# A CIN recommendation tower on 8 cores: GpSimd's order of gathers, adds and pairs, the plan of group 3, and the sum of the last tile

## The chip, the cores and the metric

The kernel runs on the 8 NeuronCores of one Trainium2 chip, as one program on each core with an eighth of the batch (128 of 1024 samples). No core speaks to another. The metric is device time in microseconds of the slowest core.

## What is computed

Each sample has 39 ids; each id fetches a row of 16 numbers from its own table (`x0`, 39 fields x 16). Two "CIN" layers follow, with S = 128 outputs each, then three small dense layers.

```
def _cin_layer(x0, xk, W, b):
    out = jnp.einsum('bhd,bmd,shm->bsd', xk, x0, W) + b[None, :, None]
    return jax.nn.relu(out)

x1 = _cin_layer(x0, x0, W1, b1)
x2 = _cin_layer(x0, x1, W2, b2)
z = jnp.concatenate([x1.sum(axis=-1), x2.sum(axis=-1)], axis=-1)
h = jnp.concatenate([z, dense_ctx], axis=1)
h = jnp.maximum(h @ W_top1 + b_top1, 0.0)
h = jnp.maximum(h @ W_top2 + b_top2, 0.0)
y = h @ W_top3
```

## The kernel before

**Tiles and groups.** A tile is 128 columns (8 samples x 16 numbers). A core has 16 tiles (t = 0 to 15) in six groups (g = 0 to 5) that begin at tiles 0, 2, 4, 7, 10 and 13. Embedding rows, products and layer 1 are made for a whole group, layer 2 for a tile.

**A group's way in.** GpSimd issues the group's gathers (indirect DMAs, L361; 44 in all: 6, 6, 8, 8, 8, 8), each 117 rows. When all of a group have landed, SyncE writes them to DRAM three times over (`circle`, L330) and reads them back shifted (`pairs`, L340, and `near`, L341). Once these have landed, the products `pairs * near` (L281) are formed in three pieces, 0, 1 and 2, by VectorE for groups 0 and 1 and by GpSimd for groups 2 to 5. TensorE turns `near` into `x0` (`turn_x0`, L406, which waits for the same loads) and runs layer 1 over the products in seven chunks, 0 to 6 (`layer1`, L436). Chunks 0 to 2 need piece 0, 3 to 5 piece 1, and 6 piece 2. ScalarE and VectorE then make `x1_high` and `x1_low`, without which layer 2 of the group can't begin.

**Layer 2.** For each tile TensorE fills ten PSUM banks one after the other (0 to 9, ring of 5; three matmuls a bank, L460 to L462). ScalarE scales seven of them by `x0` into blocks of `scaled` (L549), VectorE multiplies banks 2, 5 and 8 and adds them to blocks 0, 2 and 4 (`macs`, L614). GpSimd adds some of the blocks together (`add_block`, L372: ("add", t, n) adds block n-1 to block n of tile t). VectorE reduces what is left to `x2_sum` in four quarters (`fold`, L631; 128x32 from 128 times blocks left), the first quarter one tile later, behind bank 5. ScalarE's relu and TensorE's `sum_rows` (L468) end the tile.

**What sets the order.** Each engine runs its instructions in program order. GpSimd's is written out in the list `POOL_WORK` (L82); ("hold",) is a wait for the first bank of layer 2. For TensorE, ScalarE and VectorE the tables `NEXT`, `DENSE` and `SPREAD` (L286 to L294) say behind which bank of which tile a group's x0, chunks and maps stand, counted from the group's first tile; `PLANS` (L295) gives group 1 `NEXT`, group 2 `DENSE` (all in the tile ahead of the group) and the others `SPREAD` (over the two tiles ahead). The small top weights (1.2 MB) are loaded on SyncE's queue behind group 3's pairs.

**The end.** Behind tile 15 TensorE starts the top layer (`top_x1`, L494 and L495), sums three blocks of tile 15 by matmuls with an identity (`sum_last`, L506), VectorE having added two of its blocks (`pair_last`, L640), and VectorE reduces the sum from PSUM (L646). Then come relu, `sum_rows`, the rest of the top layer, with a bias row (L526) ahead of the last of four matmuls (L528).

## Time and profile before

| what | us |
|---|---|
| median of 3 runs (lowest, highest) | 200.15 (199.77, 202.34) |
| the profiled execution, its own time | 200.26 |
| its span on the slowest core (core 1) | 198.4 |
| spans of the 8 cores | 182.2 to 198.4 |
| core 1: busy PE / DVE / ACT / POOL | 170.5 / 129.9 / 137.3 / 132.9 |

The profile is of one execution; a span runs from a core's first to its last instruction, 1.86 us less than the execution's time. PE is TensorE, DVE VectorE, ACT ScalarE, POOL GpSimd, and SP SyncE, which only issues DMAs. All times below are from the start of the core's span.

### The profile page before, as it was taken

Reading aid. Unit: us, or ns where it says so; the run is one execution under the profiler, and the core shown is the slowest. Engines: PE = TensorE matmul, PEld = TensorE weight load, DVE = VectorE, ACT = ScalarE, POOL = GpSimd, SP = SyncE. Lnnn points to the kernel's source line nnn. Section 1 sums busy time; section 2 is a strip of 40 time slices with the busy share of each in tenths; the row PEclk is TensorE's granted clock in tenths of the full one; section 3 lists DMA queues with packets and bytes.
Section 4 is the critical chain, followed back from the end, with each engine's and each line's share of the span. In section 5 each row is a group of like instructions: output and inputs, shape, how many; then the busy total and the mean of one; then the engine's idle time right before and its main releaser. Section 6 shows DMA issues by size and latency. Waiting matters only on the chain.

```text
span 198.4 us, 2588 instructions; the slowest of 8 cores (182.2 to 198.4 us)
## 1 busy us (share of the span) xinstructions
PE 170.5 (86%) x703; PEld 128.7 (65%) x703; DVE 129.9 (65%) x297; ACT 137.3 (69%) x477; POOL 132.9 (67%) x108
## 2 busy tenths in 40 slices
PE   0994579996009999999999999999999999999984
PEld 0783458774007866777776877776777768878661
DVE  0250818692082966799579977779965698898721
ACT  3114228962235956998779997799987799999520
POOL 4788007778859833988788898825998475768500
PEclk9999579999655999999999999999999999999999
DMA  4839353014925990000176000185000000000000
GB/s 98 227 96 244 102 118 70 8 8 101 175 48 104 195 238 24 0 2 6 26 140 144 5 0 5 26 175 109 0 0 0 0 0 5 2 0 0 0 0 0
DMA packets 11406, 12.41 MB, mean 63 GB/s; under 512 B 2699, under 2 KB 9851, under 8 KB 11392
## 3 DMA queue, kind: packets, MB, share of 16 engines
q1 hardware_dynamic: 9984, 11.92, 26.7%
q0 software_dynamic: 1408, 0.34, 2.1%
q8 instruction: 5, 0.08, 0.2%
q14 instruction: 9, 0.07, 0.2%
HBM read 11.67 MB, written 0.57 MB: 62 GB/s over the span
## 4 chain that ended last, share of the span: by engine, by line
PE 66%; ACT 10%; DVE 8%; another core or an unknown queue 7%; issue 4%; DMA 3%; SPq 1%; DVEq 0%; ACTq 0%
PE y_bank L460 17%; PE y_bank L462 15%; PE y_bank L461 15%; PE x_bank L436 12%; ACT scaled L549 7%; DMA w_parts<-in_w 3%; DVE scaled L614 2%; PE p_bank L468 2%; DVE x_sum L631 1%; PE y_bank L506 1%; DVE pairs L281 1%; ACT x_high L558 1%; ACT x_bank L555 1%; PE y_bank L528 1%
## 5 line engine op out<-in xcount | busy, mean ns | idle before, releaser
L549 ACT ACTIVATE scaled<-y_bank,x 128x128 f32<-128x128 f32 x432 | 122.7, 607 | 29.0 <-PE y_bank L462 22.7
L614 DVE SCALAR_TENSOR_TENSOR scaled<-y_bank,x,scaled 128x128 f32<-128x128 f32 x192 | 72.1, 446 | 37.5 <-PE y_bank L462 17.1
L460 PE MATMUL y_bank<-w_high,x_low 128*128 128x512 f32 (+1 forms) x160 | 73.7, 460 | 13.1 <-DVE x_low L657 13.1
L372 POOL TENSOR_TENSOR scaled<-scaled 128x512 f32<-128x512 f32 x46 | 59.5, 1295 | 24.2 <-DVE scaled L614 20.7
L462 PE MATMUL y_bank<-w_high,x_high 128*128 128x512 f32 (+1 forms) x160 | 63.2, 395 | 0.0
L461 PE MATMUL y_bank<-w_low,x_high 128*128 128x512 f32 (+1 forms) x160 | 63.2, 395 | 0.0
L361 POOL DMA_INDIRECT emb<-in_table,idx x44 | 47.1, 1070 | 22.1 <-PE y_bank L462 10.8
L460 PEld LDWEIGHTS y_bank<-w_high,x_low 128*128 128x128 f32 x160 | 30.7, 192 | 24.2 <-DVE x_low L657 14.0
L631 DVE TENSOR_REDUCE x_sum<-scaled 128x32 f32<-128x640 f32 (+4 forms) x60 | 40.5, 698 | 0.0
L461 PEld LDWEIGHTS y_bank<-w_low,x_high 128*128 128x128 f32 x160 | 30.9, 193 | 8.4
L462 PEld LDWEIGHTS y_bank<-w_high,x_high 128*128 128x128 f32 x160 | 30.7, 192 | 6.9
L436 PE MATMUL x_bank<-pairs,w_parts 117*128 117x384 f32 (+3 forms) x84 | 32.3, 491 | 2.9 <-DVE pairs L281 2.6
L281 POOL TENSOR_TENSOR pairs<-pairs,near 117x1152 f32<-117x1152 f32 (+1 forms) x12 | 25.2, 2126 | 4.8 <-DMA near<-circle 4.8
L436 PEld LDWEIGHTS x_bank<-pairs,w_parts 117*128 117x128 f32 (+1 forms) x84 | 17.6, 213 | 7.9 <-issue 4.2
L412 PE MATMUL y_bank<-sel 117*117 117x468 f32 x33 | 9.8, 463 | 5.3 <-ACT sel L573 5.3
L412 PEld LDWEIGHTS y_bank<-sel 117*117 117x117 f32 x33 | 7.5, 234 | 6.8 <-ACT sel L573 5.3
L565 ACT ACTIVATE x<-x_sum 128x128 f32<-128x128 f32 x16 | 7.0, 440 | 4.0 <-DVE x_sum L646 2.2
L570 ACT ACTIVATE w_high<-scaled 128x512 fp32r<-128x512 f32 (+1 forms) x10 | 6.1, 627 | 4.6 <-DMA scaled<-in_w 4.3
L555 ACT ACTIVATE x_bank<-x_bank,b_col 128x384 f32<-128x384 f32 (+1 forms) x6 | 3.4, 559 | 6.9 <-PE x_bank L436 6.9
L468 PEld LDWEIGHTS p_bank<-row_sum,x 128*128 128x128 f32 x32 | 5.2, 188 | 4.1 <-ACT x L565 3.3
L657 DVE TENSOR_TENSOR x_low<-x_bank,x_high 128x384 fp32r<-128x384 f32 (+1 forms) x6 | 3.0, 506 | 5.5 <-ACT x_high L558 5.5
L468 PE MATMUL p_bank<-row_sum,x 128*128 128x8 f32 x32 | 5.5, 244 | 1.2 <-ACT x L565 1.2
(56 smaller groups left out, 57.3 us busy)
## 6 DMA issues: line engine op xcount, KB each, us to landing
pairs<-circle SPq DMA_DIRECT2D x8, 409.5 KB
scaled<-in_w SPq DMA_DIRECT2D x9, 256.0 KB
pairs<-circle SPq DMA_DIRECT2D x4, 351.0 KB
wt<-in_W_top SPq DMA_DIRECT2D x2, 512.0 KB
w_parts<-in_w SPq DMA_DIRECT2D x1, 819.0 KB
emb<-in_table,idx POOLq DMA_INDIRECT x44
near<-circle SPq DMA_DIRECT2D x12, 58.5 KB
pairs<-circle SPq DMA_DIRECT2D x2, 273.0 KB
```

The costliest lines, as they stand in the source:

```text
L281: return engine.tensor_tensor(out, far, base, ALU.mult)
L361: pool.indirect_dma_start(emb[:, n * D:(n + 1) * D], None, a["table"], bass.IndirectOffsetOnAxis(ap=idx[:, n:n + 1].bitcast(U32), axis=0)) ...
L372: pool.tensor_tensor(here, here, there, ALU.add).then_inc(pool_added, 1)
L412: pe.matmul(y_bank[0:JM, RING - 1, 0:4 * JM], sel[:, 0, :], sel[:, 0:4, :].rearrange("p c n -> p (c n)"), start=True, stop=True)
L436: mm = pe.matmul(x1_bank[:, 0:used[g]], w1_sum[0:rows, c, :], pairs[0:rows, g % 2, c, 0:used[g]], start=(c == 0), stop=(c == CH - 1))
L460: pe.matmul(dst, low, w2_high[:, cols], start=True, stop=False)
L461: pe.matmul(dst, high, w2_low[:, cols], start=False, stop=False)
L462: mm = pe.matmul(dst, high, w2_high[:, cols], start=False, stop=True)
L468: pe.matmul(p2_bank[:, t * per_tile:(t + 1) * per_tile], x2[:, t % 2, :], row_sum[:, :], start=True, stop=True).then_inc(p2_summed, 1)
L549: ins = act.activation(field(t, n, k), y_bank[:, q % RING, k * S:(k + 1) * S], ACT.Copy, scale=x0[:, g % 2, u * M + m:u * M + m + 1])
L614: ins = dve.scalar_tensor_tensor(out=block, in0=y_bank[:, q % RING, k * S:(k + 1) * S], scalar=x0[:, g % 2, u * M + m:u * M + m + 1], in1= ...
L631: dve.tensor_reduce(x2_sum[:, t % 2, cols], slots(t)[:, cols, pool_adds(t):, :], AX_XY, ALU.add).then_inc(reduced, 1)
```

## The change

Four things are edited. (1) `POOL_WORK` is written anew: behind the hold 12 gathers in place of 16, the adds of tile 2 ahead of group 2's pairs, four gathers in two twos around group 2's last piece, the pairs of groups 3 and 4 later in the list, 2 adds in place of 3 in tile 5. (2) Group 3 takes the plan `DENSE`: its x0 and its seven chunks stand in tile 6, not in tiles 5 and 6. (3) The last tile's blocks are summed by one VectorE reduction from SBUF; the three identity matmuls and VectorE's add are gone. (4) The bias row's matmul stands ahead of the last `sum_rows`, not between the last two matmuls.

```diff
-    POOL_WORK = [("gather", 12), ("bias",), ("hold",), ("gather", 16), ("add", 1, 1), ("add", 1, 2),
-                 ("pairs", 2, 0), ("pairs", 2, 1), ("pairs", 2, 2),
-                 ("gather", 4), ("add", 2, 1), ("add", 2, 2), ("add", 3, 1), ("add", 3, 2),
-                 ("pairs", 3, 0), ("pairs", 3, 1), ("pairs", 3, 2),
-                 ("add", 4, 1), ("add", 4, 2), ("gather", 4),
-                 ("add", 5, 1), ("add", 5, 2), ("add", 5, 3), ("gather", 4),
-                 ("add", 6, 1), ("add", 6, 2), ("add", 6, 3),
-                 ("pairs", 4, 0), ("pairs", 4, 1), ("pairs", 4, 2),
-                 ("add", 7, 1), ("add", 7, 2), ("gather", 4),
+    POOL_WORK = [("gather", 12), ("bias",), ("hold",), ("gather", 12), ("add", 1, 1), ("add", 1, 2),
+                 ("add", 2, 1), ("add", 2, 2), ("pairs", 2, 0), ("pairs", 2, 1), ("gather", 2), ("pairs", 2, 2), ("gather", 2),
+                 ("add", 3, 1), ("add", 3, 2), ("add", 4, 1), ("add", 4, 2), ("gather", 4),
+                 ("add", 5, 1), ("add", 5, 2), ("pairs", 3, 0), ("pairs", 3, 1), ("pairs", 3, 2), ("gather", 4),
+                 ("add", 6, 1), ("add", 6, 2), ("add", 6, 3), ("gather", 4),
+                 ("add", 7, 1), ("add", 7, 2), ("pairs", 4, 0), ("pairs", 4, 1), ("pairs", 4, 2), ("gather", 4),
                  ("add", 8, 1), ("add", 8, 2), ("add", 8, 3),
...
-        PLANS = {1: NEXT, 2: DENSE}
+        PLANS = {1: NEXT, 2: DENSE, 3: DENSE}
...
-                    if q == SUM_AFTER and t >= 2:
+                    if q == SUM_AFTER and 2 <= t < NT - 1:
                         sum_rows(t - 2)
...
-            for c in range(3):
+            for c in range(H1 // P):
                 if c == 2:
                     pe.wait_ge(act_scaled, NA * NT - 2)
+                if c == 3:
+                    pe.wait_ge(act_scaled, NA * NT - 1)
                 top_x1(c)
-            for n in LAST_BLOCKS:
-                sum_last(n)
-            top_x1(3)
-            sum_rows(NT - 2)
-            sum_rows(NT - 1)
+            pe.wait_ge(dve_read, NV * NT)
+            pe.matmul(h2_bank, bt2_ones[:, H2:H2 + ROWS], bt2_ones[:, 0:H2], start=True, stop=False)
+            for t in range(NT - 3, NT):
+                sum_rows(t)
...
             for k in range(H1 // P):
-                if k == H1 // P - 1:
-                    pe.matmul(h2_bank, bt2_ones[:, H2:H2 + ROWS], bt2_ones[:, 0:H2], start=False, stop=False)
...
-                    if t >= 2 and n == RELU_AFTER:
+                    if t >= 2 and n == (RELU_AFTER if t < NT - 1 else NA - 1):
                         relu_x2(t - 2)
...
-            def pair_last():
+            def fold_last():
 
                 t = NT - 1
...
-                dve.tensor_tensor(here, here, there, ALU.add).then_inc(last_paired, 1)
...
-                dve.tensor_reduce(x2_sum[:, (NT - 1) % 2, :], last_bank.rearrange("p (s k) -> p s k", k=MB),
-                                  AX_X, ALU.add).then_inc(reduced, 1)
+                dve.tensor_reduce(x2_sum[:, t % 2, :], slots(t)[:, :, pool_adds(t):, :],
+                                  AX_XY, ALU.add).then_inc(reduced, 1)
```

**GpSimd, from behind the hold to the end of group 4's work.** L361 is a gather, L372 an add, L281 a group's pairs (two large pieces, then the small one). Before:

```order
L361 DMA emb<-in_table,idx 117x16 x16
L372 TENSOR_TENSOR scaled<-scaled 128x512 x2
L281 TENSOR_TENSOR pairs<-pairs,near 117x1152 x2
L281 TENSOR_TENSOR pairs<-pairs,near 78x384
L361 DMA emb<-in_table,idx 117x16 x4
L372 TENSOR_TENSOR scaled<-scaled 128x512 x4
L281 TENSOR_TENSOR pairs<-pairs,near 117x1152 x2
L281 TENSOR_TENSOR pairs<-pairs,near 78x384
L372 TENSOR_TENSOR scaled<-scaled 128x512 x2
L361 DMA emb<-in_table,idx 117x16 x4
L372 TENSOR_TENSOR scaled<-scaled 128x512 x3
```

The same stretch of GpSimd after the change (L354, L365 and L274 are the gather, the add and the pairs there), from behind group 2's first two pieces:

```order
L354 DMA emb<-in_table,idx 117x16 x2
L274 TENSOR_TENSOR pairs<-pairs,near 78x384
L354 DMA emb<-in_table,idx 117x16 x2
L365 TENSOR_TENSOR scaled<-scaled 128x512 x4
L354 DMA emb<-in_table,idx 117x16 x4
L365 TENSOR_TENSOR scaled<-scaled 128x512 x2
L274 TENSOR_TENSOR pairs<-pairs,near 117x1152 x2
L274 TENSOR_TENSOR pairs<-pairs,near 78x384
L354 DMA emb<-in_table,idx 117x16 x4
L365 TENSOR_TENSOR scaled<-scaled 128x512 x3
L354 DMA emb<-in_table,idx 117x16 x4
```

Before, the last gathers of group 4 (the 33rd to 36th) are the x4 behind the two adds of tile 4, with group 3's pairs long ahead of them. After, they are the x4 behind group 3's pairs.

**TensorE, tile 6, banks 0 to 2 after the change** (L453 to L455 are a bank of layer 2, L399 the turn of x0, L429 chunks of layer 1):

```order
L455 MATMUL y_bank<-w_high,x_high 128x512
L399 MATMUL x_bank<-ident,near 128x39 x3
L453 MATMUL y_bank<-w_high,x_low 128x512
L454 MATMUL y_bank<-w_low,x_high 128x512
L455 MATMUL y_bank<-w_high,x_high 128x512
L429 MATMUL x_bank<-pairs,w_parts 128x384 x2
L453 MATMUL y_bank<-w_high,x_low 128x512
```

Before, group 3's x0 and its chunks 0 to 5 stood in tile 5, and only chunk 6 in tile 6.

## Rows read from the trace of the kernel before

**Rows 1.** Spans and granted TensorE clock of each core.

```profile
core 1: 198.4 us, clock 0.948
...
core 5: 182.2 us, clock 0.995
```

**Rows 2.** Waits of core 1, whole run: who waited for what, us in total, times, longest.

```profile
PE y_bank L460 <- DVE x_low L657: 13.1, 3, 11.3
...
DVE scaled L614 <- remote: 9.5, 1, 9.5
```

**Rows 3.** Timeline of TensorE, core 1: start, us, engine, line, operation, out<-in, shapes, count.

```profile
68.88 0.48 PE L460 MATMUL y_bank<-w_high,x_low 128*128 128x512 f32 x1
...
70.86 1.46 PE L436 MATMUL x_bank<-pairs,w_parts 117*128 117x384 f32 x4
...
81.40 0.50 PE L460 MATMUL y_bank<-w_high,x_low 128*128 128x512 f32 x1 [0.32 <-DVE x_low L657]
...
88.47 0.48 PE L460 MATMUL y_bank<-w_high,x_low 128*128 128x512 f32 x1
...
115.58 0.47 PE L460 MATMUL y_bank<-w_high,x_low 128*128 128x512 f32 x1
...
144.72 0.81 PE L436 MATMUL x_bank<-pairs,w_parts 117*128 117x384 f32 x2
```

**Rows 4.** Timeline of GpSimd, core 1: start, us, operation; in brackets the idle time before.

```profile
57.56 6.21 POOL L281 TENSOR_TENSOR pairs<-pairs,near 117x1152 f32<-117x1152 f32 x3 [1.99 <-DMA near<-circle]
...
88.34 1.29 POOL L372 TENSOR_TENSOR scaled<-scaled 128x512 f32<-128x512 f32 x1 [0.76 <-DVE scaled L614]
...
93.64 0.99 POOL L361 DMA_INDIRECT emb<-in_table,idx  x1 [0.27 <-issue]
...
110.16 6.33 POOL L281 TENSOR_TENSOR pairs<-pairs,near 117x1152 f32<-117x1152 f32 x3 [0.63 <-DMA near<-circle]
...
123.22 0.99 POOL L361 DMA_INDIRECT emb<-in_table,idx  x1 [0.27 <-issue]
...
138.80 6.32 POOL L281 TENSOR_TENSOR pairs<-pairs,near 117x1152 f32<-117x1152 f32 x3 [2.14 <-DMA near<-circle]
```

**Rows 5.** Timeline of VectorE, core 1: its part of bank 5 in tile 2.

```profile
66.37 1.51 DVE L614 SCALAR_TENSOR_TENSOR scaled<-y_bank,x,scaled 128x128 f32<-128x128 f32 x4 [0.41 <-ACT scaled L549]
```

**Rows 6.** Table by stretch, core 1: us, TensorE busy (instructions), granted clock, DMA share, GB/s.

```profile
59.10:64.90 5.80, 5.76 (x14) 0.50 0.54 104
```

**Rows 7.** Table by stretch, core 4, behind a wait of 2.54 us.

```profile
67.00:70.50 3.50, 3.50 (x10) 0.53 0.15 41
```

**Rows 8.** Timeline of core 1 behind the last tile: GpSimd and VectorE.

```profile
184.97 1.28 POOL L372 TENSOR_TENSOR scaled<-scaled 128x512 f32<-128x512 f32 x1 [0.17 <-POOL scaled L372]
...
185.53 1.26 DVE L640 TENSOR_TENSOR scaled<-scaled 128x512 f32<-128x512 f32 x1
...
186.72 1.06 DVE L631 TENSOR_REDUCE x_sum<-scaled 128x32 f32<-128x256 f32 x3
...
189.55 0.69 DVE L646 TENSOR_REDUCE x_sum<-y_bank 128x128 f32<-128x512 f32 x1 [1.77 <-PE y_bank L506]
```

**Rows 9.** Chain of work that ended last, core 1: start, us, what.

```profile
193.90 0.62 PE y_bank L526 x2
```

**Rows 10.** VectorE's groups by form, core 1: count | busy us, mean ns | idle before.

```profile
L631 DVE TENSOR_REDUCE x_sum<-scaled 128x32 f32<-128x896 f32 x4 | 4.2, 1076 | 0.0
...
L631 DVE TENSOR_REDUCE x_sum<-scaled 128x32 f32<-128x256 f32 x4 | 1.5, 414 | 0.0
```

**Rows 11.** DMA queues, core 1, 85 to 95 us: packets, MB, share.

```profile
q14 instruction: 2, 0.02, 0.6%
```

**Rows 12.** DMA queues, core 1, 129 to 137 us.

```profile
q1 hardware_dynamic: 965, 1.37, 81.7%
q14 instruction: 2, 0.02, 1.1%
```

**Rows 13.** Waits of TensorE, core 5, 22 to 184 us.

```profile
PE y_bank L460 <- DVE x_low L657: 5.6, 3, 2.5
```

More of the change, by code:

```diff
@@ L495, in top_x1 @@
                 pe.matmul(h1_banks[c], wt1[:, 0, cols], p1[:, :], start=False, stop=False)
-            def sum_last(n):
-                if n == 3:
-                    pe.wait_ge(pool_added, pool_steps(NT))
-                    pe.wait_ge(dve_read, NV * (NT - 1) + 2)
-                if n == 4:
-                    pe.wait_ge(last_paired, 1)
-                if n == 6:
-                    pe.wait_ge(act_scaled, NA * NT)
-                mm = pe.matmul(last_bank, blocks_ident[:, :], scaled[:, (NT - 1) % BUFFERS, n, :],
-                               start=(n == LAST_BLOCKS[0]), stop=(n == LAST_BLOCKS[-1]))
-                if n == LAST_BLOCKS[-1]:
-                    mm.then_inc(last_summed, 1)
-            for c in range(3):
+            for c in range(H1 // P):
                 if c == 2:
                     pe.wait_ge(act_scaled, NA * NT - 2)
+                if c == 3:
+                    pe.wait_ge(act_scaled, NA * NT - 1)
                 top_x1(c)
-            for n in LAST_BLOCKS:
-                sum_last(n)
-            top_x1(3)
-            sum_rows(NT - 2)
-            sum_rows(NT - 1)
+            pe.wait_ge(dve_read, NV * NT)
+            pe.matmul(h2_bank, bt2_ones[:, H2:H2 + ROWS], bt2_ones[:, 0:H2], start=True, stop=False)
+            for t in range(NT - 3, NT):
+                sum_rows(t)
             pe.wait_ge(p2_copied, 1)
@@ L524, in _ @@
             for k in range(H1 // P):
-                if k == H1 // P - 1:
-                    pe.matmul(h2_bank, bt2_ones[:, H2:H2 + ROWS], bt2_ones[:, 0:H2], start=False, stop=False)
                 pe.wait_ge(h1_by_dve if k % 2 else h1_by_act, k // 2 + 1)
-                mm = pe.matmul(h2_bank, h1[:, k, :], wt2[:, k, :], start=(k == 0), stop=(k == H1 // P - 1))
+                mm = pe.matmul(h2_bank, h1[:, k, :], wt2[:, k, :], start=False, stop=(k == H1 // P - 1))
             mm.then_inc(top_sum, 1)
@@ L632, in fold @@
                                   AX_XY, ALU.add).then_inc(reduced, 1)
-            def pair_last():
+            def fold_last():
                 t = NT - 1
-                here, there = scaled[:, t % BUFFERS, 4, :], scaled[:, t % BUFFERS, 5, :]
-                dve.wait_ge(act_scaled, NA * t + 6)
+                dve.wait_ge(act_scaled, NA * NT)
                 dve.wait_ge(dve_read, NV * NT)
-                dve.tensor_tensor(here, here, there, ALU.add).then_inc(last_paired, 1)
-            def fold_last():
-                dve.wait_ge(last_summed, 1)
+                dve.wait_ge(pool_added, pool_steps(NT))
                 dve.wait_ge(folded, NT - 2)
-                dve.tensor_reduce(x2_sum[:, (NT - 1) % 2, :], last_bank.rearrange("p (s k) -> p s k", k=MB),
-                                  AX_X, ALU.add).then_inc(reduced, 1)
+                dve.tensor_reduce(x2_sum[:, t % 2, :], slots(t)[:, :, pool_adds(t):, :],
+                                  AX_XY, ALU.add).then_inc(reduced, 1)
             def copy_x0(g):
@@ L700, in _ @@
                         macs(t, *n)
-                    if what == "behind" and t == NT - 1 and n[0] == 2:
-                        pair_last()
                     if what == "behind" and t == 0 and n[0] == 0:
```

4 lines of the change are left out of this document (removed).

## The prediction, written before the kernel ran

> **What bounds the kernel now.** I read the view of the cores first: core 1 is the slowest with 198.4 us, core 5 the fastest with 182.2 [rows 1]. The waits of core 1 say why. VectorE once stood idle for 9.5 us for something the trace doesn't name ("remote"), and in the same stretch TensorE waited 11.3 us for `x_low` of group 1 [rows 2]. Behind that point TensorE has no gap worth the name until the last tile: of its 13.1 us of waiting for `x_low` 11.3 are that one wait [rows 2]. So from 59 us on core 1 is bound by TensorE's order of work, and the reader should take its timeline as a ruler [rows 3]. Tile 3, which carries group 2's layer 1 densely, runs from 68.88 to 81.40, that is 12.52 us. Tile 4, a plain one, runs from 81.40 to 88.47: 7.07. Tile 8 begins at 115.58. Chunk 0 of a dense plan is issued 1.98 us behind its tile's start (68.88 to 70.86).
>
> The second ruler is GpSimd [rows 4]. A gather costs 1.27 us with the gap ahead of it (0.99 and 0.27), so four cost 5.1. An add costs 1.3, with 0.17 between two [rows 4, 8]. Three pieces of pairs cost 6.3, of which I give each large one 2.67 and the small one 1.0. And between the last gather of a group and the moment at which its pairs can be formed lie the landing, three writes and six reads of DRAM: for group 4 from 94.63 (93.64 + 0.99) to 110.16, where GpSimd was idle up to that moment, 15.5 us; for group 5 from 124.22 to 138.80, with 2.1 us of idle ahead, 14.6 us. I call this the **delivery** and take 15.0. Before, it is hidden: group 4's gathers end at 94.63, and its chunk 0 is due in tile 8 at 115.58 + 1.98 = 117.56.
>
> **The start** (12 gathers in place of 16 behind the hold). Group 2's eight gathers are the first eight in both lists, so its loads start as before, and so do they land (GpSimd found them at 57.56 [rows 4]). Nothing ahead of tile 2 moves on any engine. The four gathers that are put off delay group 3 alone.
>
> **Group 2's pairs behind tile 2's adds.** The second add of tile 2 needs VectorE's part of bank 5, which on core 1 ends at 66.37 + 1.51 = 67.9 [rows 5]. The add ends at 69.2, piece 0 at 71.9. TensorE wants chunk 0 at 70.86 [rows 3]: a new wait of **1.1 us** in tile 3. Piece 1 (74.5), two gathers (77.0) and piece 2 (78.0) then keep up: chunk 3 stands two banks of 0.7 and three chunks of about 0.65 behind chunk 0, so at 75.2 or later, and chunk 6 five banks and six chunks, so at 79.2 or later. On a core without the long wait the move helps: there tile 2's adds came late, and TensorE waited up to 2.5 us for `x_low` [rows 13], which goes. That core is not the slowest.
>
> **Tiles 4 to 6.** Tile 4 now begins at 82.5. Its second add, released by VectorE, stood at 88.34 [rows 4], now 89.4, and ends at 90.7. From there GpSimd has no gap: four gathers (95.8), two adds (98.5), piece 0 of group 3 (101.2), pieces 1 and 2 (104.8), four gathers (110.0). Group 3's loads are in time: its last gather ends near 80.6 (78.0 and two gathers), plus the delivery 95.6. TensorE: tile 5 plain, 89.6 to 96.6; tile 6 dense, chunk 0 due at 98.6, piece 0 there at 101.2. That is a wait of **2.6 us**. Moving layer 1 itself costs nothing: before, tiles 4 to 7 took 34.18 us (81.40 to 115.58); three plain ones and a dense one are 3 x 7.07 + 12.52 = 33.73, a gain of **0.45**. Tile 7 begins at 111.8, tile 8 at 118.8.
>
> **Group 4 is what decides.** Its last gather ends at 110.0 in place of 94.6; with the delivery its pairs and its x0 are there at 125.0, and piece 0 is formed at 127.7. TensorE wants x0 at about 119.8 and chunk 0 at 118.8 + 1.98 = 120.8, and everything of layer 2 stands behind it on its queue. That is a wait of **6.9 us**, with ScalarE and VectorE starved beside it. The sum up to chunk 0 of group 4: 1.1 + 2.6 - 0.45 + 6.9 = 10.1 us (127.7 against 117.56). With a delivery of 14.6 or 15.5 it is 9.7 or 10.6.
>
> **The clock.** TensorE has 5.2 us without work there, a bank, and another 1.2. In the rows of before the granted clock fell in such gaps: on core 1 it stood at 0.50 (1.2 of 2.4 GHz) for 5.8 us behind the long wait [rows 6], which loses 2.9; on core 4, behind 2.54 us of waiting, at 0.53 for 3.5 us [rows 7], which loses 1.6. The wait of tile 8 lies between; I take **2.3**. Bounds: 0 if it doesn't fall, 4.5 if it falls behind the wait of tile 6 too.
>
> **Group 5 and the rest.** Pairs of group 4 end at 131.3, four gathers at 136.5, delivery 151.5, piece 0 at 154.2. Its chunk 0 was 144.72 - 115.58 = 29.14 behind tile 8's start [rows 3], so it is now due at 125.7 + 29.1 = 154.9, or 157.2 with the slow clock. No wait, by 0.7 to 3. The other adds end before their folds need them; GpSimd's last adds keep their distance to TensorE. One add less in tile 5 costs VectorE 128 elements a quarter, in a stretch in which it waits for others anyway.
>
> **The end.** Before, GpSimd's last add ends at 184.97 + 1.28 = 186.25, VectorE's own add of two blocks runs from 185.53 to 186.79, three folds from 186.72 take 1.06, and the last reduction begins at 189.55 and takes 0.69 [rows 8]. After, the folds begin 1.3 us earlier, at 185.4, and end near 186.5, behind the last add. Then comes one reduction of 4 blocks, 2048 elements a partition. No row shows such a size. By the rows of its kin, 896 elements in 1076 ns and 256 in 414 [rows 10], an element costs 1.03 ns over a base of 0.15: 2.27 us. The bounds are that, and 2.46 at 1.2 ns an element. It ends at 188.8 in place of 190.24: **-1.45**. The bias row leaves the chain, in which it has 0.62 [rows 9]: **-0.6**, since TensorE is idle while VectorE reduces. That idle time may cost some clock, at most the 1.6 above. One rule bears on the add that goes. The Trainium skill ("SBUF — State Buffer", section "SBUF: two separate sides") says that VectorE with two SBUF inputs and GpSimd lock one pair of ports against each other for a whole instruction. By it the add of two blocks took 1.26 us only because it stood until GpSimd's ended at 186.25; the rows fit (it ended 0.54 later), and by the rule the new reduction, with one input, is not held up.
>
> **Sum.** 10.1 + 2.3 - 1.45 - 0.6 = 10.3 us. Core 1's span goes from 198.4 to 208.7; 1.86 us lie around a span (200.26 against 198.4), so the profiled execution would take 210.6. That execution lies 0.1 above the median of the runs, 200.15: I forecast **210.5 us**, 5% slower. Its own range is 207 (delivery 14.6, no fall of the clock) to 214 (15.5, two falls, 1.6 at the end). Less than 2% either way, 4 us, is about what a measurement of this kernel can't tell from no change.
>
> **Rivals.**
> *The long wait goes (chance 0.13, about 198).* The 9.5 us of "remote" on core 1 fall together with group 2's loads while GpSimd still issues gathers; after the change these end about 5 us sooner. Against it: core 5 has the same concurrency and no such wait. If it goes, tile 2 starts some 9.4 us earlier, and the 2.9 us of slow clock behind it go too: 210.5 - 9.4 - 2.9 = 198.2, with group 4's wait unchanged. No change.
> *Every core runs like core 5 (0.06, about 193).* This is the other side. Its place is the first 60 us of cores 1 and 3, its price 16 us (198.4 against 182.2). 182.2 + 10.3 - up to 2.5 [rows 13] + 1.86 gives 192 to 194. It decides once no core ends more than some 3 us behind core 5. Against it: the runs shown lie at 199.8 to 202.3, so each had such a core, and nothing of the change lies ahead of that stage.
> *The moved burst of loads holds an engine up (0.10, 213 to 220).* Group 3's loads and the top weights behind them now start near 85 us on core 1 (80.6 and the first third of the delivery). Two instruction fetches lie at 85 to 95 [rows 11], where before only gathers ran beside them. If one engine stands for its fetch as VectorE once stood 9.5 us [rows 2], the time is up to 9.5 longer. Against it: at 129 to 137 two fetches lie in group 5's burst, with a DMA share of 81.7% [rows 12], and nobody waited. The Trainium skill ("Runtime: NRT & Kernel Launch", section "Instruction fetch mechanics") says that a sequencer fetches its next block by a DMA queue of its own while it executes the current one, which would make this rival nothing; rows 12 agree.
> *Group 4 comes sooner than I reckon (0.09, 203 to 207).* It needs 4 us less of GpSimd's time or of delivery than any row shows, or a clock that never falls and a cheaper tile 6.
>
> The forecast itself has 0.62. The range 202 to 216 leaves out the first two rivals and the upper half of the third, and so holds about 8 in 10. Faster by over 2%: 0.06; within: 0.13; slower: 0.81.
>
> **What would show it.** TensorE's waits name `near<-circle` and GpSimd's pairs for x0 and chunk 0 of group 4, 5 to 7 us in sum, on all eight cores; chunk 0 of group 3 waits 2 to 3 us for piece 0. GpSimd has no gap from tile 4's adds to group 4's last gather, and SyncE issues group 4's loads some 15 us later. The granted clock falls in tile 8 or 9. The last reduction takes 2.2 to 2.5 us, and no bias row lies between the last two matmuls of the chain. I am wrong if group 4's pairs are formed before TensorE asks for them, if the cores' spans lie all near 190, or if a "remote" wait appears behind 60 us.

## The result, and the profile after

The changed kernel takes 208.06 us (median of 4 runs, 204.99 to 209.02), the kernel before on the same chip 199.96 (4 runs, 199.28 to 202.34). The ratio of the undisturbed executions, which are fewer than all, is 1.033 with a 95% interval from 1.017 to 1.049. So the changed kernel is slower, but this measurement alone leaves open whether by more than the 2% that I took as the limit of what can be told; e1 below, 209.5 us beside 200.4, shows that it is. The forecast was 210.5, its range 202 to 216. The direction and the time are right; the sum behind them is not, as the rows show. The profiled execution took 209.02 us.

The view of the cores, after:

```profile
core 0: 194.0 us, clock 0.938
core 1: 206.7 us, clock 0.917
...
core 4: 207.2 us, clock 0.813
```

Core 1 answers to core 1 of [rows 1]: 206.7 against 198.4, +8.3 us. Core 4, at 207.2, is the slowest here; its granted clock was below full for most of the program, and I come back to it at the end. I read core 1, since the forecast was made on it.

A program of this kind needs milestones. On TensorE the turning of a group's x0 stands at a fixed place: group 2's behind bank 0 of tile 3, group 4's in tile 8, group 5's in tile 11. Before, on core 1 (start, us, engine, line, what):

```profile
69.75 0.38 PE L406 MATMUL x_bank<-ident,near 39*128 39x39 f32 x3
...
116.46 0.38 PE L406 MATMUL x_bank<-ident,near 39*128 39x39 f32 x3
...
143.61 0.38 PE L406 MATMUL x_bank<-ident,near 39*128 39x39 f32 x3
```

After, on core 1, the same three, with group 3's in tile 6, and between them each start of chunk 0 that waited (in brackets the idle time and what ended it):

```profile
62.56 0.38 PE L399 MATMUL x_bank<-ident,near 39*128 39x39 f32 x3
...
65.09 1.21 PE L429 MATMUL x_bank<-pairs,w_parts 117*128 117x384 f32 x3 [1.25 <-POOL pairs L274]
...
90.72 0.38 PE L399 MATMUL x_bank<-ident,near 39*128 39x39 f32 x3
...
94.45 0.94 PE L429 MATMUL x_bank<-pairs,w_parts 117*128 117x384 f32 x1 [2.45 <-POOL pairs L274]
...
119.66 0.54 PE L399 MATMUL x_bank<-ident,near 39*128 39x39 f32 x3 [4.93 <-DMA near<-circle]
...
122.46 0.98 PE L429 MATMUL x_bank<-pairs,w_parts 117*128 117x384 f32 x1 [0.69 <-POOL pairs L274]
...
151.49 0.38 PE L399 MATMUL x_bank<-ident,near 39*128 39x39 f32 x3
```

| stretch on core 1 | before | after | difference |
|---|---|---|---|
| to group 2's x0 | 69.75 | 62.56 | -7.2 |
| group 2's x0 to group 4's | 46.71 | 57.10 | +10.4 |
| group 4's x0 to group 5's | 27.15 | 31.83 | +4.7 |
| group 5's x0 to VectorE's last group of multiply-adds | 40.31 | 40.27 | 0.0 |
| from there to the last reduction of the program | 11.80 | 12.21 | +0.4 |

The waits of the middle are those of the brackets: 1.25 for group 2's pairs, 2.45 for group 3's, 4.93 for group 4's transfers (`near<-circle`) and 0.69 for its pairs, 9.3 us in all. That is less than the 15.1 by which the two stretches grew. The rest is the clock (stretch, us, TensorE busy, granted clock, DMA share, GB/s):

```profile
50.00:54.00 4.00, 1.30 (x3) 0.52 0.88 182
54.00:56.00 2.00, 2.00 (x6) 0.50 0.58 96
...
94.00:98.00 4.00, 3.55 (x7) 0.57 0.00 0
119.00:127.00 8.00, 6.65 (x15) 0.50 0.00 0
192.00:196.60 4.60, 4.50 (x23) 1.00 0.00 0
196.60:204.00 7.40, 6.08 (x18) 0.54 0.00 0
```

Behind tile 6's wait and behind tile 8's TensorE ran at its lower level (1.2 of 2.4 GHz). The stretch that [rows 6] show behind the stall of tile 1 is still there (the first two rows, 50 to 56 us). Those behind tile 6 and tile 8 are new, and so is the one at the end.

Group 4, on GpSimd (answers to the rows of 93.64 and 110.16 in [rows 4]):

```profile
91.68 6.16 POOL L274 TENSOR_TENSOR pairs<-pairs,near 117x1152 f32<-117x1152 f32 x3
...
101.86 1.00 POOL L354 DMA_INDIRECT emb<-in_table,idx  x1 [0.27 <-issue]
...
119.69 2.63 POOL L274 TENSOR_TENSOR pairs<-pairs,near 117x1152 f32<-117x1152 f32 x1 [4.73 <-DMA near<-circle]
```

Its last gather ends at 102.86 in place of 94.63, and GpSimd, which had 0.63 us of idle ahead of group 4's pairs, now has 4.73: the delivery took 16.8 us.

The end, on VectorE (answers to the rows of 186.72 and 189.55 in [rows 8]; the last row is the program's last reduction):

```profile
193.18 1.05 DVE L609 TENSOR_REDUCE x_sum<-scaled 128x32 f32<-128x256 f32 x3
194.28 2.29 DVE L619 TENSOR_REDUCE x_sum<-scaled 128x128 f32<-128x2048 f32 x1
...
203.97 0.42 DVE L697 TENSOR_REDUCE y_col<-h 128x1 f32<-128x256 f32 x1
```

And the start, from the table of waits of core 1 (answers to [rows 2]):

```profile
PE y_bank L453 <- DVE x_low L630: 7.5, 4, 5.4
...
DVE scaled L592 <- remote: 3.6, 1, 3.6
```

The longest wait for `x_low` is 5.4 in place of 11.3, VectorE's unnamed wait 3.6 in place of 9.5. When they end is seen beside GpSimd. Before (its last gather of the row of sixteen, and the multiply-adds that VectorE then begins):

```profile
51.84 1.00 POOL L361 DMA_INDIRECT emb<-in_table,idx  x1 [0.27 <-issue]
...
55.30 1.47 DVE L614 SCALAR_TENSOR_TENSOR scaled<-y_bank,x,scaled 128x128 f32<-128x128 f32 x4 [9.52 <-remote]
```

After (its last of the row of twelve, and the same multiply-adds):

```profile
46.25 0.99 POOL L354 DMA_INDIRECT emb<-in_table,idx  x1 [0.27 <-issue]
...
48.85 1.49 DVE L592 SCALAR_TENSOR_TENSOR scaled<-y_bank,x,scaled 128x128 f32<-128x128 f32 x4 [3.59 <-remote]
```

### The profile page after: what moved, and what is told of

Its sections match the earlier page's. It is cut to its first block, busy times and chain, and to the rows that moved or that the text cites. A ratio compares the mean times of both kernels' runs of the same rounds, so it can differ in the third digit from the quotient of the medians.

```text
span 207.2 us, 2572 instructions; the slowest of 8 cores (194.0 to 207.2 us)
## 1 busy us (share of the span) xinstructions
PE 186.4 (90%) x697; PEld 145.0 (70%) x697; DVE 132.6 (64%) x296; ACT 142.4 (69%) x477; POOL 132.8 (64%) x107
## 4 chain that ended last, share of the span: by engine, by line
PE 57%; DMA 13%; POOL 12%; DVE 6%; ACT 5%; issue 3%; SPq 2%; DVEq 0%; POOLq 0%
PE y_bank L453 15%; PE y_bank L454 14%; PE y_bank L455 14%; PE x_bank L429 9%; POOL pairs L274 6%; POOL emb L354 5%; DMA near<-circle 5%; ACT scaled L527 3%; DMA scaled<-in_w 3%; DVE scaled L592 3%; DMA emb<-in_table,idx 2%; POOL scaled L365 2%; DMA circle<-emb 2%; PE y_bank L506 2%; DVE x_sum L609 1%
## 5 line engine op out<-in xcount | busy, mean ns | idle before, releaser
L527 ACT ACTIVATE scaled<-y_bank,x 128x128 f32<-128x128 f32 x432 | 127.1, 510 | 38.5 <-PE y_bank L455 37.2
L592 DVE SCALAR_TENSOR_TENSOR scaled<-y_bank,x,scaled 128x128 f32<-128x128 f32 x192 | 74.1, 458 | 47.8 <-PE y_bank L455 39.1
L453 PE MATMUL y_bank<-w_high,x_low 128*128 128x512 f32 (+1 forms) x160 | 81.0, 506 | 3.7 <-DVE x_low L630 3.7
L365 POOL TENSOR_TENSOR scaled<-scaled 128x512 f32<-128x512 f32 x45 | 58.1, 1293 | 38.4 <-DVE scaled L592 25.6
L454 PE MATMUL y_bank<-w_low,x_high 128*128 128x512 f32 (+1 forms) x160 | 69.3, 433 | 0.0
L455 PE MATMUL y_bank<-w_high,x_high 128*128 128x512 f32 (+1 forms) x160 | 69.1, 432 | 0.0
L354 POOL DMA_INDIRECT emb<-in_table,idx x44 | 48.5, 1103 | 14.8 <-issue 11.4
L453 PEld LDWEIGHTS y_bank<-w_high,x_low 128*128 128x128 f32 x160 | 35.5, 222 | 14.6 <-DVE x_low L630 4.6
L454 PEld LDWEIGHTS y_bank<-w_low,x_high 128*128 128x128 f32 x160 | 35.6, 222 | 9.6 <-issue 4.2
L455 PEld LDWEIGHTS y_bank<-w_high,x_high 128*128 128x128 f32 x160 | 35.4, 222 | 6.9
L429 PE MATMUL x_bank<-pairs,w_parts 117*128 117x384 f32 (+3 forms) x84 | 35.0, 525 | 2.1 <-POOL pairs L274 1.9
L274 POOL TENSOR_TENSOR pairs<-pairs,near 117x1152 f32<-117x1152 f32 (+1 forms) x12 | 25.0, 2107 | 6.4 <-DMA near<-circle 6.3
L429 PEld LDWEIGHTS x_bank<-pairs,w_parts 117*128 117x128 f32 (+1 forms) x84 | 17.9, 218 | 7.4 <-issue 4.7
L399 PE MATMUL x_bank<-ident,near 39*128 39x39 f32 x16 | 2.4, 259 | 5.3 <-DMA near<-circle 5.3
L399 PEld LDWEIGHTS x_bank<-ident,near 39*128 39x128 f32 x16 | 1.6, 158 | 7.5 <-DMA near<-circle 5.8
```

Source lines behind the costliest of these rows:

```text
L274: return engine.tensor_tensor(out, far, base, ALU.mult)
L354: pool.indirect_dma_start(emb[:, n * D:(n + 1) * D], None, a["table"], bass.IndirectOffsetOnAxis(ap=idx[:, n:n + 1].bitcast(U32), axis=0)) ...
L365: pool.tensor_tensor(here, here, there, ALU.add).then_inc(pool_added, 1)
L429: mm = pe.matmul(x1_bank[:, 0:used[g]], w1_sum[0:rows, c, :], pairs[0:rows, g % 2, c, 0:used[g]], start=(c == 0), stop=(c == CH - 1))
L453: pe.matmul(dst, low, w2_high[:, cols], start=True, stop=False)
L454: pe.matmul(dst, high, w2_low[:, cols], start=False, stop=False)
```

## Experiments

All runs beside the kernel before, whose median was 200.4 us for e1 to e4, 199.7 for e5 to e8, 200.0 for e9 to e11 and 200.1 for e12. Medians are given with the lowest and highest run. Each profile has some slow cores, which stall in tile 1 as core 1 does, and some quick ones, and they are not always the same; I compare slow with slow. In the diffs "pairs 3" stands for the three entries of group 3's pairs.

**e1, the changed kernel again.**

> The changed kernel once more, beside its parts on one chip. Theory (group 4 late): 205 to 209 us; TensorE waits 5 to 7 us in sum for near<-circle and for GpSimd's pairs of group 4, on every core, and TensorE's clock falls behind that wait. Theory (the end): from the start of VectorE's last group of multiply-adds to the start of its last reduction of the program 11.9 to 12.3 us, against 11.8 before. If a core without a wait named remote and without any wait for group 4 were as slow as the others, both would be wrong.

209.5 us (206.7 to 210.2). On the four slow cores group 2's x0 is turned at 59.7 to 63.7, from it to group 4's pass 55.5 to 57.7 us, to group 5's 30.4 to 31.5 more, and the end takes 11.9 to 12.2. The waits for group 4, x0 and chunk 0 together, are 5.3 to 6.2 us on three of the slow cores and 1.75 on the fourth, core 5, so not 5 to 7 on every core as I expected; core 5 had 0.50 of its clock from 96 to 102 us, behind tile 6's wait, and asked for group 4's x0 later. With that, the picture of core 1 holds.

**e2, GpSimd's old list.** `POOL_WORK` is that of before, the rest is the changed kernel. Its first entries:

```
-("hold",), ("gather", 12), ("add", 1, 1), ("add", 1, 2), ("add", 2, 1), ("add", 2, 2), ("pairs", 2, 0), ...
+("hold",), ("gather", 16), ("add", 1, 1), ("add", 1, 2), ("pairs", 2, 0), ("pairs", 2, 1), ("pairs", 2, 2), ...
```

> The changed kernel with GpSimd's old list of work; group 3's layer 1 stays in tile 6 and the new end stays. Theory (the list is the cause): group 4 is delivered by the time tile 8 asks for it, and the time is 199.5 to 201.5: that of before, -0.45 for group 3's layer 1, +0.1 to +0.4 for the end. Rival (the dense tile 6 or the new end is the cause): it stays above 204. Rival (the end brings the 2.05 us that I forecast): 197 to 198.

199.45 us (198.6 to 200.1), 1 us below the kernel before. All of the loss is the list's. The slow cores take 46.2 to 46.3 us from group 2's x0 to group 4's, before 46.7: group 3's layer 1 in tile 6 is worth the 0.45 that I gave it. Group 2's x0 on the two slowest cores is turned at 68.0 and 68.5 again, so the 6 us of the start are the list's too. The new end took 11.8 to 12.2 us on five cores and 10.8 to 11.1 on three. On those three the granted clock fell as well, but was full again after 3 to 4 us, where on the others it stayed at 0.50 for 6 to 7. So the new end saved up to 1.0 us where the clock was low for a shorter time.

**e3, the old end.** List and plan are the changed kernel's, the end is that of before.

```
-pe.wait_ge(dve_read, NV * NT)
-pe.matmul(h2_bank, bt2_ones[:, H2:H2 + ROWS], bt2_ones[:, 0:H2], start=True, stop=False)
...
+for n in LAST_BLOCKS:
+    sum_last(n)
...
```

> The changed kernel with the old end: VectorE's add of two blocks, TensorE summing the last tile's blocks, the bias row in the chain. Theory (TensorE loses its clock while VectorE reduces alone): 0.1 to 0.5 us less than the changed kernel on a core's span from its last multiply-adds, the last matmuls again at a granted clock of 1.0; on the clock of the whole kernel no difference that can be measured, 205 to 209. By my forecast (the new end saves 2.05): 2 us more than the changed kernel, 207 to 211.

208.2 us (207.1 to 210.2). The stretch of the end takes 11.79 or 11.80 us on every core, in e1 11.9 to 12.2. The new end saves nothing here. What it did on core 1 is in the table of stretches above: to 196.6 the clock was full, behind it 0.54, where before it was full to the end:

```profile
190.20:196.00 5.80, 4.42 (x24) 1.00 0.00 0
```

**e4, group 4's gathers sooner.**

```
-("add", 3, 2), ("add", 4, 1), ("add", 4, 2), ("gather", 4), ("add", 5, 1), ("add", 5, 2), pairs 3, ("gather", 4),
+("add", 3, 2), ("gather", 4), ("add", 4, 1), ("add", 4, 2), ("gather", 4), ("add", 5, 1), ("add", 5, 2), pairs 3,
```

> The changed kernel with one move: group 4's first four gathers ahead of tile 4's adds, its last four behind them, none behind group 3's pairs. Its last gather then ends some 11 us sooner, near 91 us in place of 102.9 on core 1. Theory (group 4 is what decides): the wait in tile 8 falls from 5 to 7 us to nothing (106 from the delivery of 15, tile 8 asks near 112), the clock no longer falls there, and the time is 5 to 8 us below the changed kernel, 199 to 202; group 3's pairs are as late as before or later by up to 4, so the wait in tile 6 stays at 1 to 4. Rival (the time is lost in the early stall and in the clock, not in tile 8): no change, 205 to 209. Rival (tile 6 takes the wait over): 203 to 206 with a wait of 5 or more for group 3's pairs.

203.2 us (201.0 to 204.1): 6 us of the 9 are gone by this one move, with the dense tile, the new end and the order of group 2 left in place. No core waits for group 4's x0 any more. From group 3's x0 to group 4's the slow cores now take 24.4 to 25.7 us in place of the 27.2 to 29.5 of e1, and on to group 5's 29.1 in place of 30.4 to 31.5. The last 2 us above 27.1 are group 4's pairs, which in this list stand behind tile 7's adds. The time is above the 199 to 202 of my theory, 3.8 above e2's: group 3's pairs are still late. TensorE waits 2.4 to 3.0 us for them, the clock falls behind that (0.50 from 96 to 100 us on core 5), and the stretch takes 24.4 or more where e2 with the old list takes 19.6.

**e5, twelve gathers alone.** The kernel before, with the last four of the sixteen, and all that follow, put off.

```
-("hold",), ("gather", 16), ("add", 1, 1) ...        ("add", 3, 1), ("add", 3, 2), ("pairs", 3, 0)
+("hold",), ("gather", 12), ("add", 1, 1) ...        ("add", 3, 1), ("add", 3, 2), ("gather", 4), ("pairs", 3, 0)
```

> The kernel before with one move: twelve gathers behind the hold in place of sixteen; the other four of group 3 and group 4 follow as before, four behind group 2's pairs and four more behind tile 3's adds. Theory (the stall of the slow cores in tile 1 lasts as long as GpSimd issues gathers): on the slow cores the wait named remote of VectorE's multiply-adds falls from 8 to 9.5 us to 3 to 4, tile 2 begins 5 to 6.5 us sooner, group 2's x0 is turned near 62 to 64 us in place of 68 to 70, and the time is 194 to 196. Rival (the shorter stall of the changed kernel comes from its dense tile or from chance): 199 to 201. Rival (group 3 now comes late and gives it back): TensorE waits over 4 us for near<-circle or the pairs of group 3 on the slow cores, 198 or more.

202.3 us (201.7 to 205.1): my theory's time is wrong, its first half is right. On the two slow cores group 2's x0 is turned at 62.3 and 64.3, and VectorE's wait in tile 1 is 3.6 and 3.7 us. But then group 3 is late. GpSimd on slow core 5, and TensorE's wait for it there:

```profile
58.46 6.33 POOL L281 TENSOR_TENSOR pairs<-pairs,near 117x1152 f32<-117x1152 f32 x3 [7.27 <-DMA near<-circle]
...
68.80 1.00 POOL L361 DMA_INDIRECT emb<-in_table,idx  x1 [0.27 <-issue]
...
85.59 5.22 POOL L281 TENSOR_TENSOR pairs<-pairs,near 117x1152 f32<-117x1152 f32 x2 [5.33 <-DMA near<-circle]
...
85.56 0.37 PE L406 MATMUL x_bank<-ident,near 39*128 39x39 f32 x3 [1.53 <-DMA near<-circle]
...
88.37 1.62 PE L436 MATMUL x_bank<-pairs,w_parts 117*128 117x384 f32 x2 [1.46 <-POOL pairs L281]
```

The two waits are small, 1.53 and 1.46 us, and yet group 3's x0 to group 4's takes 31.3 us in place of 27.1. The rest is the clock behind them:

```profile
85.00:95.00 10.00, 7.98 (x22) 0.66 0.31 97
```

On core 5, 1.5 ahead of the turn and 4.2 behind it give back the 6 us of the start. Core 7, the slowest, loses 3.3 us more behind group 5's x0: there TensorE waits 1.55 us for group 5's pairs, and the clock is 0.66 from 145 to 150 us. On the quick cores, which had nothing to gain, only the loss is left: 189.5 to 194.6 us, where the five quick ones of before have 182.2 to 184.8. The first row shows what to do: GpSimd stood idle for 7.27 us ahead of group 2's pairs, and the four gathers that it had put off would fit there.

**e6, matmuls that nobody reads, ahead of the last sums.**

```
+if t == NT - 1:
+    for n in range(6):
+        pe.matmul(y_bank[:, 0, :], x1_high[:, 0, 0:P], w2_high[:, 0:BANK], start=True, stop=True)
 sum_rows(t)
```

> The changed kernel with six matmuls of 512 columns whose result nobody reads, set on TensorE between the bias row and the last tile's column sums. Theory (the end gained nothing because the granted clock falls to its lower level behind the small matmuls): the last two microseconds of matmuls run at a granted clock of 1.0, and from VectorE's last group of multiply-adds to its last reduction 10.0 to 11.2 us pass in place of 11.9 to 12.3, with up to 0.7 given back because the six stand ahead of the sums; the kernel 1 to 2 us below the changed kernel's 209.5 of this chip. Rival (something else in the chain is longer): 11.9 or more.

A miss: 211.0 us (209.2 to 211.2), the end 11.8 on two cores, 13.2 on two and 14.7 to 14.8 on four. The six stand behind the point at which the clock falls, and are themselves slowed by it. On the two cores with 11.8 the clock was full again behind them (core 0: 1.00 from 186 us on), which paid back no more than they cost; on the four with 14.7 to 14.8 it stayed at 0.50 for 9 us or more. Core 1, in two stretches of one microsecond and one of three:

```profile
182.00:183.00 1.00, 1.00 (x6) 1.00 0.00 0
183.00:184.00 1.00, 1.00 (x5) 0.69 0.00 0
184.00:187.00 3.00, 3.00 (x10) 0.50 0.00 0
```

TensorE has no gap in these rows. Up to 183.5 it works through the small matmuls of the top layers (128 columns), so here the clock fell behind busy time, not behind idle time. The waiting for VectorE is not what starts the fall, as my account for e3 had it.

**e7, the wait of tile 8 filled.**

```
+pe.wait_ge(x0_copied, g)
+for n in range(18 if g == 4 else 0):
+    pe.matmul(x0_bank[:, :], x1_high[:, 0, 0:P], w2_high[:, 0:BANK], start=True, stop=True)
 pe.wait_ge(pairs_in[g], 16 * 2 * J)
-pe.wait_ge(x0_copied, g)
```

> The changed kernel with 18 matmuls of 512 columns whose result nobody reads, set on TensorE ahead of its wait for group 4's x0; at 0.23 us each they fill 4.1 us of the wait of tile 8. Theory (behind the wait the clock falls and costs 2 to 3 us beyond the wait): the granted clock behind tile 8's wait stays near 1.0 on the cores where it lasts 4 us or more, and the slow cores need 1.5 to 3 us less from group 4's x0 to group 5's (31.8 to 33.9 in the changed kernel's profile, 27.1 if nothing waits): 206.5 to 208. On cores whose wait was shorter they cost up to 2 us. Rival (the fall costs nothing, only the wait does): 209 to 211.

210.0 us (208.2 to 211.6), so no gain overall, but the profile answers the question. The 18 took 4.36 us. On three cores they lasted beyond the delivery, as on slow core 5:

```profile
117.37 4.36 PE L399 MATMUL x_bank<-w_high,x_high 128*128 128x512 f32 x18
121.66 0.38 PE L402 MATMUL x_bank<-ident,near 39*128 39x39 f32 x3
...
121.00:125.00 4.00, 4.00 (x19) 1.00 0.00 0
125.00:129.00 4.00, 4.00 (x16) 1.00 0.03 2
```

There the clock stayed full, nothing waited, and the next stretch took 27.12 us, that of a kernel without a late group. Core 7 of e1, whose x0 was turned at nearly the same time, 120.96, without a filling, had 0.50 in the same eight microseconds, and took 31.5:

```profile
121.00:125.00 4.00, 3.31 (x9) 0.50 0.00 0
125.00:129.00 4.00, 4.00 (x10) 0.50 0.00 0
```

On the other five cores the filling ended before the delivery, a wait was left behind it, and the stretch took 30.2 to 31.8. So a late group costs its wait, and then some 4 us between the half clock and a second wait.

**e8, what I took for the best.** e5's list, the dense tile 6, the new end and e6's matmuls; against e5:

```
-PLANS = {1: NEXT, 2: DENSE}
+PLANS = {1: NEXT, 2: DENSE, 3: DENSE}
...
-for n in LAST_BLOCKS:
-    sum_last(n)
...
+for n in range(6):
+    pe.matmul(y_bank[:, 0, :], x1_high[:, 0, 0:P], w2_high[:, 0:BANK], start=True, stop=True)
...
```

> What should be best: the kernel before with twelve gathers behind the hold, group 3's layer 1 dense in tile 6, the new end, and six matmuls of 512 columns ahead of the last sums to hold the clock. By the parts: -5 to -6.5 for the shorter stall, -0.45 for the dense tile, -0.8 to -1.5 for the end: 192 to 194. Rival (a group comes late for it): a wait of over 3 us for near<-circle or pairs on the slow cores, 196 or more.

206.0 us (204.1 to 207.5), a miss by 12. It rests on the theories of e5 and e6 and has the losses of both: 50.3 us from group 2's x0 to group 4's on slow core 5 (46.3 in e2), 31.7 on to group 5's, an end of up to 14.7.

**e9, tile 1's adds ahead of the last four gathers.** The kernel before, one move:

```
-("hold",), ("gather", 16), ("add", 1, 1), ("add", 1, 2), ("pairs", 2, 0)
+("hold",), ("gather", 12), ("add", 1, 1), ("add", 1, 2), ("gather", 4), ("pairs", 2, 0)
```

> The kernel before with one move of another kind: of the sixteen gathers behind the hold the last four stand behind tile 1's two adds, and still ahead of group 2's pairs, in a stretch in which GpSimd was idle for 7.3 us on a slow core of the run with twelve gathers. Theory (the stall of tile 1 ends with the first unbroken row of gathers, and twelve gathers alone lost their gain because groups 3 and 4 came late): tile 2 begins 5 to 6 us sooner on the slow cores, group 2's x0 is turned near 62 to 64 us in place of 68 to 70, all later gathers keep their place, nothing waits for them, and the time is 194 to 196. Rival (the stall lasts as long as any gathers are issued, adds or not): 199 to 201 with the stall as long as before. Rival (group 3's layer 1, asked for 5.5 us sooner, now waits for its delivery): 197 to 199.

194.4 us (192.6 to 195.8) against 200.0 (199.3 to 200.9). In the profiled execution, the fastest of the seven (192.6), the slow cores end at 188.7 to 190.8 us, where core 1 ended at 198.4. Core 1's waits:

```profile
DVE scaled L614 <- remote: 3.7, 1, 3.7
```

3.7 in place of the 9.5 of [rows 2], group 2's x0 at 62.2 in place of 69.75, and from there to group 4's 46.8: nothing given back.

**e10, with the dense tile 6 and the bias row moved.** Against e9:

```
-PLANS = {1: NEXT, 2: DENSE}
+PLANS = {1: NEXT, 2: DENSE, 3: DENSE}
...
 sum_rows(NT - 2)
+pe.wait_ge(dve_read, NV * NT)
+pe.matmul(h2_bank, bt2_ones[:, H2:H2 + ROWS], bt2_ones[:, 0:H2], start=True, stop=False)
 sum_rows(NT - 1)
...
```

> The same move with group 3's layer 1 dense in tile 6 and the bias row ahead of the last sum, with the old way of summing the last tile. Theory (the old end keeps TensorE's clock, so that the bias row is the only part of the new end that pays): from VectorE's last group of multiply-adds to its last reduction 11.1 to 11.3 us on every core, in place of 11.8; with the dense tile's 0.45 and its 7 us of slack for group 3, 193 to 195, at or below the run with the move alone. Rival (the bias row was hidden beside ScalarE and VectorE in the chain): 11.7 to 11.8 us.

193.8 us (192.4 to 193.9), not to be told from e9. The end takes 11.35 us on five cores: the bias row is worth 0.44, not 0.62. On three it takes 13.0: there the clock fell some 8 us behind VectorE's last multiply-adds (0.50 for 3 us), although the six wide matmuls of the old end are in place. It did so on no core of any run that had the bias row in its old place.

**e11, group 4 late.** The kernel before, one move:

```
-("add", 4, 2), ("gather", 4), ("add", 5, 1), ("add", 5, 2), ("add", 5, 3), ("gather", 4),
+("add", 4, 2),                ("add", 5, 1), ("add", 5, 2), ("add", 5, 3), ("gather", 8),
```

> The kernel before with group 4's last four gathers put off from behind tile 4's adds to behind tile 5's, everything else as before. Theory (group 4 alone accounts for most of the loss): its last gather ends near 105 us on a slow core in place of 94.6, the delivery of 15 to 17 brings its x0 near 120 to 122, asked for near 116, and piece 0 follows 2.7 later: a wait of 6 to 9 us in tile 8 and a fall of the clock behind it (up to 2), 206 to 211. Rival (the late group is hidden, and the loss needs the dense tile 6 or the changed order of adds): 200 to 203.

208.3 us (202.0 to 211.1), as slow as the changed kernel. Slow core 3:

```profile
102.67 1.00 POOL L361 DMA_INDIRECT emb<-in_table,idx  x1 [0.27 <-issue]
...
119.89 2.64 POOL L281 TENSOR_TENSOR pairs<-pairs,near 117x1152 f32<-117x1152 f32 x1 [6.94 <-DMA near<-circle]
...
110.44 0.49 PE L460 MATMUL y_bank<-w_high,x_low 128*128 128x512 f32 x1 [1.62 <-issue]
...
110.75 1.50 DVE L614 SCALAR_TENSOR_TENSOR scaled<-y_bank,x,scaled 128x128 f32<-128x128 f32 x4 [3.79 <-remote]
...
119.87 0.38 PE L406 MATMUL x_bank<-ident,near 39*128 39x39 f32 x3 [1.63 <-DMA near<-circle]
...
122.68 0.98 PE L436 MATMUL x_bank<-pairs,w_parts 117*128 117x384 f32 x1 [1.53 <-POOL pairs L281]
```

Group 4's last gather ends at 103.67, its transfers are in at 119.89 (16.2 us). The stretch from group 3's x0 to group 4's takes 31.7 us and the next one 31.3, where 27.1 each is undisturbed: 8.8 together. The waits of 1.63 and 1.53 account for the smaller part. The clock took some (0.58 from 119.8 to 128.0), and TensorE also stood in tile 7: from 108 to 112 it was busy for 1.79 us of 4. The row of 110.75 is VectorE's part of tile 6's last bank. By the code that part waits for TensorE's bank and ScalarE's block, and for no add of GpSimd. Its wait of 3.79 us has no name, as in tile 1, and ends 2.0 us behind the last of the eight gathers, which stand in one row here (the last ends at 108.73). On cores 1 and 2 VectorE has an unnamed wait at the same place (1.5 and 1.3 us), and ScalarE one of 2.6 and 2.4 us that ends 1.9 and 1.4 us behind the last gather; the other five cores have none. It adds nothing to the total on core 3: TensorE still came 1.63 us too early for group 4's x0, which was turned when its transfers were in. So this run shows that a late group 4 by itself can cost what the changed kernel loses.

**e12, eight gathers first.** e10 with another size:

```
-("hold",), ("gather", 12), ("add", 1, 1), ("add", 1, 2), ("gather", 4),
+("hold",), ("gather", 8), ("add", 1, 1), ("add", 1, 2), ("gather", 8),
```

> The fastest version so far, with only eight gathers ahead of tile 1's adds and eight behind them: the same question with another size. Theory (the stall of tile 1 ends when the first unbroken row of gathers ends): it ends near 42 to 44 us on the slow cores in place of 49, no longer behind tile 1's own last matmuls near 47, so that of the 5.3 us of TensorE's wait for x_low 2 to 3 are left; group 2's x0 is turned near 59 to 61 in place of 62 to 64 and the time is 190.5 to 192.5, against 193.8 with twelve. Rival (the stall ends when something that starts at a fixed time is in, such as group 2's transfers, and twelve had already taken what there is): 193 to 194.5. Rival (eight gathers behind the adds make a stall of their own, as the last eight of sixteen did): 196 to 200.

192.2 us (191.5 to 193.7) against 200.1 (199.1 to 200.8), 4% below the kernel before. That is the lowest median here, but its range overlaps that of e10 (192.4 to 193.9), so that eight are better than twelve is shown by the stall and not by the time. The slowest core, and its unnamed wait, which no longer lies in tile 1 but at 55.5 us, in tile 2:

```profile
core 5: 190.2 us, clock 0.982
...
DVE scaled L614 <- remote: 1.5, 1, 1.5
```

Group 2's x0 is turned at 60.3 and 60.7 on the two slowest cores. Over all profiles, on the two cores that stall longest: with sixteen gathers in the first unbroken row 68.0 to 69.8 us, with twelve 61.1 to 64.5, with eight 60.3 and 60.7.

## Why the prediction was right, and where it was not

**What decides (right).** Group 4's late delivery is the greater part of the cause. e2 takes the list back and the loss is gone, e4 moves only group 4's gathers and 6 of 9 us are gone, e11 puts off only group 4's gathers and loses 8. By the rows of core 1, group 4's waits and the clock behind them are 9.6 of the 15.5 us lost in the middle; group 3's wait with its clock is 4.7, and group 2's wait 1.25.

**The waits of the middle (right).** Forecast 1.1, 2.6 and 6.9; the idle time measured on core 1 is 1.25, 2.45 and 5.62 (4.93 and 0.69). The forecast's 6.9 is by how much chunk 0 is issued later, and so measured it was 6.7: 122.46, where tile 8 began at 113.80 and chunk 0 was due 1.98 later. The 1.0 between 5.62 and 6.7 is the work between the two waits, done at the half clock. Some luck is in it: the delivery took 16.8 and not 15.0, GpSimd's last gather ended 7.1 us earlier than I said (102.86 for 110.0), and TensorE asked for x0 5.1 us earlier (114.7 for 119.8), so that the errors cancel. And not all eight cores have 5 to 7 us: cores 1, 3, 4 and 5 have 5.2 to 6.0, the others 2.5 to 4.2. The dense tile's 0.45 was 0.4 to 0.5 (e2).

**The start (wrong, -7.2 where I said nothing moves).** "Nothing ahead of tile 2 moves on any engine" is the step that failed. On core 1 group 2's x0 is 7.2 us sooner, of which 0.6 was there before the first layer 2. I had it as a rival, "the long wait goes", at 0.13, and in the form that it goes altogether. What is shown is that its length follows the row of gathers: the last of sixteen ends at 52.84 and VectorE goes on at 55.30, the last of twelve ends at 47.24 and it goes on at 48.85. e5 and e9, which change nothing else of the start, repeat it, and e11 shows an unnamed wait of the same kind in tile 7, beside eight gathers in one row. My evidence against it was core 5, which issues the same gathers without a wait. That is still so: why only some cores stall stays open.

**The clock (mis-sized).** I took 2.3 us with a bound of 4.5, and the measured figure is above the bound. The two stretches grew by 15.1; without the 9.3 of waits and with the 0.45 gained, 6.2 remain, and the rows at 0.57 and 0.50 are where they went: about 2 behind tile 6, 4 behind tile 8. The half level lasted from about 118.4 to 128.4 us on core 1, behind an idle time that had begun at 114.7. I had priced it between [rows 7] and [rows 6], 3.5 us at 0.53 and 5.8 us at 0.50, and had put the second fall, that of tile 6, at nothing. e7 shows the same sum from the other side: with the wait filled, 27.12 in place of 31.5. In e5 two small waits were followed by a fall: 0.66 over ten microseconds, with waits of 1.5 and 1.5 us. The 1.25 us of tile 3 were not: the clock stayed at 1.00 from 60 to 76 us.

**The end (wrong: +0.4 in place of -2.05).** The first half was right: from VectorE's last group of multiply-adds to the end of its reduction pass 4.81 us in place of 6.32, that is -1.51 (forecast -1.45), and the one reduction of 2048 elements takes 2.29 (forecast 2.27). The three folds ahead of it ran beside GpSimd's last add (192.81 to 194.08) and took 1.05 us, as long as without it [rows 8]. That agrees with the rule of the Trainium skill ("SBUF — State Buffer", section "SBUF: two separate sides") that I had cited: it names VectorE instructions with two inputs in SBUF, and the folds have one. But from there to the program's last reduction pass 7.40 us in place of 5.48. The six matmuls of the old end that TensorE loses were 512 columns wide, and without them it comes out of its small matmuls at 0.54 of its clock. That the old end keeps the clock is shown on every core of e3; that it is the wide matmuls among its parts that do so is my reading, and e10 and e12 speak against it in part: they keep the six wide matmuls and move only the bias row, and the clock fell on three and two of their eight cores. e6, which set six wide ones behind the small ones, brought it back on two cores. What in the old end keeps the clock stays open. I named such a loss ("at most the 1.6 above") and left it out of the sum. The growth of 1.9 should have the bias row's gain of 0.44 (e10) in it, which leaves some 2.4 for the clock.

**The sum.** -7.2 for the start, -0.45 for the dense tile, +9.3 of waits, +6.2 of clock, +0.4 at the end make +8.3, the difference of core 1's spans (the waits counted as idle time). The forecast was +10.3: two errors, of 7.2 and 1.3 us, lie one way, and two, of 3.9 and 2.5, the other. That the time came within 1.2% owes much to luck. That group 4 decides does not: e2, e4 and e11 show it without the sum.

**The rivals.** No engine was held up by the moved burst of group 3's loads and the top weights: no unnamed wait of a microsecond or more lies behind 60 us on any core of the changed kernel. That agrees with what the Trainium skill ("Runtime: NRT & Kernel Launch", section "Instruction fetch mechanics") says of fetching ahead. Whether the stall of tile 1, and that of tile 7 in e11, is such a fetch that does come late stays open: the trace names nothing as its releaser, and no run here took fetches away.

## What to carry to other kernels

Ask of each moved transfer when its consumer will want it, and count back the whole delivery: here 15 to 17 us lie between a group's last gather and its pairs, so four gathers that ended 9 us later cost the kernel 4% (e11). An engine that issues a long unbroken row of gathers may hold others up in ways no dependency shows; breaking the row with work that is due anyway was worth 3% (e9) and, with the dense tile and the moved bias row, 4% (e12), as long as no gather moved behind GpSimd's idle stretch ahead of group 2's pairs (e5). And a saving on one engine's chain must be checked against what it takes away from TensorE: with the old end, whose matmuls look like overhead, the clock stayed up for the chain behind it on every core, and with the new one it fell on every core.
